# Row tiles on the first load queue, four instruction orders laid out anew, narrower dummy matmuls, and one tile's q/k split on GpSimd

### Which function is being tuned?

```python
# x: (8, 512, 128); 16 query heads, 4 key heads, head size 8; hidden 384
def ffn(x, w_gate, w_up, w_down):            # int weights times 1/127
    return (silu(x @ w_gate.T) * (x @ w_up.T)) @ w_down.T

def attn(x, ...):
    q, k, v = x @ Wq + bq, x @ Wk + bk, x @ Wv + bv
    logits = einsum('bghnd,bmhd->bghnm', q / 8 ** 0.5, k)       # causal mask
    out = einsum('bghnm,bmhd->bghnd', softmax(logits), v)
    return (layernorm(out) * ln_g + ln_b) @ Wo + bo

x = x + 0.5 * ffn(layernorm(x), ...)
x = x + attn(layernorm(x), ...)
x = x + 0.5 * ffn(layernorm(x), ...)
```

### What was edited?

SyncE issues one load of tiles 2 and 3 together as its second load, in front of the weights; tile 1 stays the only load of ScalarE. The dummy matmuls have 128 columns in place of 256, and there are 40 in place of 19, 32 of them ahead of the first transpose in place of 15. The steps q_split.1, q_rest.1, k_split.1 and k_rest.1 on GpSimd take the place of q_low.1 and k_low.1 on VectorE. The table load for the exponentials stands ahead of ScalarE's first copies of ln2. The load of the bias rows is 48 rows high in place of 34. The lists of all four engines are written in another order over their whole length; only their beginnings are shown.

```diff
@@ -35,64 +35,66 @@
 FFN_SCALE = {"silu": 0.5 * SILU_SCALE ** 2, "gated": 0.25 * SILU_SCALE ** 3}
 MASKED = -1e30
 BANK = 512
-WARM_COLUMNS = 256
+WARM_COLUMNS = 128
 
 
 
 PE_ORDER = """
-    warm.13/7 warm.14/7 turn.ln1.0/1 warm.15/7 warm.16/7 turn.ln1.1/0 gate.front.0/2 up.front.0/5 warm.17/7 gate.front.1/4
-    up.front.1/0 turn.ln1.2/6 down.front.0.0/5 turn.ln1.3/4 down.front.1.0/2 gate.front.2/6 up.front.2/5 gate.front.3/0
-    up.front.3/3 bias.0/4 down.front.2.0/1 turn.ln2.0/2 down.front.3.0/5 turn.ln2.1/6 k.0/1 q.0/3 k.1/4 q.1/6 v.0/2 q_spread.0/3
-    q_spread.1/0 wo_mean.0/1 turn.ln2.2/5 scores.0.2/4 scores.0.0/2 scores.0.3/3 scores.1.2/0 scores.0.1/6 turn.ln2.3/1 q.2/2
-    k.2/5 k.3/1 q.3/6 scores.1.5/2 mturn.0/4 scores.1.6/1 scores.1.3/3 scores.1.1/5 q_spread.2/0 scores.1.4/2 scores.1.7/6
-    scores.1.0/1 v.1/3 v.2/4 v.3/5 scores.2.0/2 logits.0.2/3 scores.2.9/4 mturn.1/6 scores.2.10/0 q_spread.3/2 scores.2.4/5
-    scores.2.7/1 scores.2.2/4 logits.1.3/3 logits.1.6/0 scores.2.1/6 logits.1.0/5 logits.1.1/2 logits.0.1/4 scores.2.6/3
...
+    warm.13/7 warm.14/7 warm.15/7 warm.16/7 warm.17/7 warm.18/7 warm.19/7 warm.20/7 warm.21/7 warm.22/7 warm.23/7 warm.24/7
+    warm.25/7 warm.26/7 warm.27/7 warm.28/7 warm.29/7 warm.30/7 warm.31/7 turn.ln1.0/5 warm.32/7 warm.33/7 warm.34/7 warm.35/7
+    warm.36/7 turn.ln1.1/6 gate.front.0/3 up.front.0/4 gate.front.1/0 up.front.1/2 warm.37/7 turn.ln1.2/6 down.front.0.0/5
+    turn.ln1.3/4 warm.38/7 down.front.1.0/1 gate.front.2/5 gate.front.3/6 up.front.2/2 up.front.3/3 bias.0/0 down.front.2.0/6
+    turn.ln2.0/4 down.front.3.0/2 k.0/5 turn.ln2.1/0 q.0/6 v.0/2 v.1/5 q.1/2 turn.ln2.2/6 q_spread.0/1 wo_mean.0/4 k.1/2 q.2/0
+    scores.0.0/1 scores.0.2/4 q_spread.1/6 scores.0.1/3 scores.0.3/2 k.2/1 turn.ln2.3/0 scores.1.4/5 scores.1.0/4 scores.1.2/1
+    scores.1.6/3 mturn.0/6 k.3/2 q.3/0 q_spread.2/5 logits.0.1/6 scores.1.3/0 scores.1.1/1 scores.1.5/3 logits.0.0/4 scores.1.7/2
+    scores.2.0/5 logits.0.2/0 scores.2.9/3 scores.2.4/4 scores.2.3/2 scores.2.1/1 mturn.1/0 mix.0.3 mix.0.1 v.3/6 v.2/3 mix.0.2
...
 SCALAR_ORDER = """
-    gate_weights.0 high.ln1.0 up_weights.0 high.ln1.1 silu.front.0 down_weights.0 silu.front.1 high.ln1.2 high.ln1.3 q_weights.0
-    silu.front.2 silu.front.3 bo_all.0 turned.ln2.0 turned.ln2.1 k_high.0 q_high.0 k_high.1 q_high.1 v_copy.0 spread_copy.0
-    spread_copy.1 turned.ln2.2 turned.ln2.3 q_high.2 k_high.2 k_high.3 m_rows.0 q_high.3 exp_table.0 spread_copy.2 v_copy.1
...
+    high.ln1.0 gate_weights.0 up_weights.0 high.ln1.1 silu.front.0 down_weights.0 silu.front.1 high.ln1.2 high.ln1.3 q_weights.0
+    silu.front.2 silu.front.3 exp_table.0 turned.ln2.0 bo_all.0 k_high.0 turned.ln2.1 q_high.0 v_copy.0 q_high.1 turned.ln2.2
+    v_copy.1 spread_copy.0 q_high.2 k_high.1 spread_copy.1 k_high.2 turned.ln2.3 m_rows.0 k_high.3 q_high.3 spread_copy.2 exp.0.1
...
 VECTOR_ORDER = """
-    mean.0 stats.ln1.0 aggr.ln1.0 stats.ln1.1 aggr.ln1.1 stats.ln1.2 norm.ln1.0 aggr.ln1.2 stats.ln1.3 norm.ln1.1 low.ln1.0
-    aggr.ln1.3 low.ln1.1 norm.ln1.2 heads.0 bq_scaled.0 hmul.front.0.0 norm.ln1.3 hmul.front.1.0 wo_g.0 low.ln1.2
-    residual.front.0 stats.ln2.0 low.ln1.3 aggr.ln2.0 residual.front.1 bias_high.0 stats.ln2.1 hmul.front.2.0 aggr.ln2.1
-    norm.ln2.0 hmul.front.3.0 bias_low.0 norm.ln2.1 residual.front.2 stats.ln2.2 residual.front.3 aggr.ln2.2 stats.ln2.3 k_low.0
-    aggr.ln2.3 q_low.0 k_low.1 q_low.1 norm.ln2.2 wo_centred.0 norm.ln2.3 rmax.0.0 rmax.0.2 rmax.0.1 rmax.0.3 rmax.1.2 rmax.1.5
...
+    mean.0 stats.ln1.0 aggr.ln1.0 stats.ln1.1 aggr.ln1.1 stats.ln1.2 norm.ln1.0 stats.ln1.3 aggr.ln1.2 aggr.ln1.3 norm.ln1.1
+    low.ln1.0 low.ln1.1 norm.ln1.2 bq_scaled.0 norm.ln1.3 hmul.front.0.0 bias_high.0 hmul.front.1.0 residual.front.0 low.ln1.2
+    low.ln1.3 stats.ln2.0 residual.front.1 aggr.ln2.0 stats.ln2.1 bias_low.0 aggr.ln2.1 hmul.front.2.0 norm.ln2.0 hmul.front.3.0
+    residual.front.2 heads.0 norm.ln2.1 stats.ln2.2 residual.front.3 aggr.ln2.2 stats.ln2.3 k_low.0 aggr.ln2.3 q_low.0 norm.ln2.2
+    wo_g.0 wo_centred.0 rmax.0.0 rmax.0.2 norm.ln2.3 rmax.0.1 rmax.0.3 rmax.1.4 rmax.1.2 rmax.1.6 rmax.1.0 rmax.1.3 rmax.1.1
...
 POOL_ORDER = """
-    masks.2 masks.0 var_eps.ln1.0 power.ln1.0 var_eps.ln1.1 power.ln1.1 var_eps.ln1.2 power.ln1.2 var_eps.ln1.3 ident16.0
-    power.ln1.3 pair.0 spread.0 v_weights.0 k_weights.0 masks.1 spread.1 var_eps.ln2.0 power.ln2.0 var_eps.ln2.1 power.ln2.1
-    carry.0 carry.1 var_eps.ln2.2 power.ln2.2 var_eps.ln2.3 k_diag.0 power.ln2.3 k_diag.1 q_split.2 q_rest.2 k_split.2 k_split.3
-    k_rest.2 q_split.3 k_rest.3 carry.3 carry.2 q_rest.3 k_diag.2 k_diag.3 var_eps.inner.1 power.inner.1 var_eps.inner.0
...
+    masks.2 ident16.0 masks.0 var_eps.ln1.0 power.ln1.0 var_eps.ln1.1 power.ln1.1 var_eps.ln1.2 spread.0 power.ln1.2
+    var_eps.ln1.3 power.ln1.3 masks.1 v_weights.0 k_weights.0 pair.0 spread.1 var_eps.ln2.0 power.ln2.0 var_eps.ln2.1 power.ln2.1
+    carry.2 var_eps.ln2.2 power.ln2.2 k_diag.0 q_split.1 var_eps.ln2.3 q_rest.1 power.ln2.3 k_split.1 q_split.2 k_rest.1 q_rest.2
+    carry.1 k_diag.1 k_split.2 carry.3 k_split.3 k_rest.2 carry.0 k_rest.3 k_diag.3 q_split.3 k_diag.2 q_rest.3 var_eps.inner.1
...
@@ -116,7 +118,7 @@
 SMALL = {"bq": (0, 1), "ln_g": (1, 2), "ln_b": (2, 3), "heads": (3, 3 + H), "pair": (3 + H, 3 + H + IN_PAIR),
          "low_slot": (3 + H + IN_PAIR, 4 + H + IN_PAIR)}
 SMALLS = 4 + H + IN_PAIR
-BIAS_ROWS = KB + IN_PAIR
+BIAS_ROWS = 48
 QUARTERS = P // KB
 
 
@@ -255,7 +257,7 @@
 
         done = {kind: ctx.enter_context(nc.semaphore(f"{kind}_done")) for kind in KINDS}
         landed = {n: ctx.enter_context(nc.semaphore(f"{n}_landed")) for n in
-                  ("x0", "x1", "x2", "x3", "wg", "wu", "wd", "wq", "small", "bias", "wkv", "wo")}
+                  ("x0", "x1", "x2", "wg", "wu", "wd", "wq", "small", "bias", "wkv", "wo")}
         stored = ctx.enter_context(nc.semaphore("y_stored"))
         zeroed, ones_set, ident_built, spread_zeroed, rows_zeroed = (ctx.enter_context(nc.semaphore(n)) for n in (
             "warm_zeroed", "ones_set", "ident_built", "spread_zeroed", "rows_zeroed"))
@@ -276,6 +278,7 @@
         @block.sync
         def _(sp):
             sp.dma_start(x_rows[:, 0, :], x[0:P, :]).then_inc(landed["x0"], 16)
+            sp.dma_start(x_rows[:, 2:4, :], x[2 * P:4 * P, :].rearrange("(i p) d -> p i d", p=P)).then_inc(landed["x2"], 16)
             sp.dma_start(wg_i[:, :], wg).then_inc(landed["wg"], 16)
             sp.dma_start(wu_i[:, :], wu).then_inc(landed["wu"], 16)
             sp.dma_start(wd_i[:, :], wd).then_inc(landed["wd"], 16)
@@ -382,7 +385,7 @@
             def q_spread(i):
 
                 pe.wait_ge(*after(*rest_of("q", i)))
-                pe.wait_ge(*after("spread", 1))
+                pe.wait_ge(done["spread"], 2)
                 ps = begin("q_spread", i, known=[rest_of("q", i)])
                 for g in range(G):
                     for n in range(2):
@@ -419,7 +422,7 @@
                 t, a, z = score_parts(i)[c]
                 pe.wait_ge(*after("k_diag", a // PER_TILE))
                 pe.wait_ge(*after("spread_copy", i))
-                pe.wait_ge(*after("masks", 2))
+                pe.wait_ge(done["masks"], 3)
                 ps, n = begin("scores", i, c), ROWS * (z - a)
                 last = part(ps[:, 0:n], q_rows[:, t, :, :], k_diag[:, :, a:z, :, :], start=True)
                 if z == t + 1:
@@ -487,8 +490,6 @@
         def _(act):
             activate, copy = nc.scalar.activation, nc.scalar.copy
             act.dma_start(x_rows[:, 1, :], x[P:2 * P, :]).then_inc(landed["x1"], 16)
-            act.dma_start(x_rows[:, 2, :], x[2 * P:3 * P, :]).then_inc(landed["x2"], 16)
-            act.dma_start(x_rows[:, 3, :], x[3 * P:4 * P, :]).then_inc(landed["x3"], 16)
             nc.scalar.preload_act_table_set("silu_and_others")
 
             def gate_weights(_):
@@ -617,7 +618,7 @@
 
             def stats(name, i):
                 if name == "ln1":
-                    dve.wait_ge(*load_of(f"x{i}"))
+                    dve.wait_ge(*load_of(f"x{min(i, 2)}"))
                 else:
                     dve.wait_ge(*after(*{"ln2": ("residual", "front"), "inner": ("attend",), "ln3": ("x_att",)}[name], i))
                 return v.bn_stats(ln[name]["bn"][:, i, :], source[name](i))
```

More of the change, by code:

```diff
@@ new lines @@
+    mix.0.0 scores.2.6/0 scores.2.10/2 logits.1.5/4 scores.2.5/6 logits.1.6/1 scores.2.8/3 q_spread.3/5 scores.2.7/0 scores.2.2/4
+    logits.1.4/2 logits.1.0/1 scores.2.11/6 scores.3.1/4 logits.1.1/3 scores.3.12/0 scores.3.8/5 logits.1.2/1 scores.3.2/2
+    scores.3.14/6 scores.3.5/3 logits.1.3/0 mturn.2/1 mix.1.0 mix.1.4 mix.1.7 mix.1.2 mix.1.5 mix.1.3 mix.1.1 mix.1.6 oturn.0/0
+    logits.2.0/1 scores.3.13/3 logits.2.3/4 scores.3.0/5 logits.2.5/6 scores.3.3/2 logits.2.6/1 scores.3.11/3 scores.3.7/0
@@ new lines @@
+    logits.2.10/4 logits.2.4/6 logits.2.1/5 scores.3.15/3 scores.3.6/2 logits.2.9/1 scores.3.10/4 logits.2.7/0 scores.3.4/6
```

(53 more changed lines are left out.)

### What did one profiled run look like?

The page is one execution under the profiler, slowest core; times in us unless marked ns, Lnnn a source line. Parts: engine busy times, 40 slices in busy tenths (PEclk is TensorE's granted clock), DMA queues, the critical chain, the costliest instruction groups (busy, mean ns, idle before and its releaser), DMA issues.

```text
span 66.5 us, 2148 instructions; the slowest of 8 cores (64.7 to 66.5 us)
## 1 busy us (share of the span) xinstructions
PE 58.8 (88%) x769; PEld 43.4 (65%) x769; DVE 47.9 (72%) x145; ACT 41.3 (62%) x94; POOL 25.9 (39%) x69
## 2 busy tenths in 40 slices
PE   2971499999999999999999999997999998997950
PEld 1731299989788767565685454973773994895930
DVE  4343476888869999999999999920657235998740
ACT  0603564352965697889816999354999974766400
POOL 2873494167795899900000000400082920431000
PEclk9999955999999999999999999999999999999999
DMA  0768500000000000000000000000000000000121
GB/s 0 174 121 194 149 9 0 0 0 5 10 0 0 0 0 20 0 0 0 0 10 0 0 0 0 10 0 0 10 0 0 0 10 0 0 0 0 48 80 39
DMA packets 2206, 1.48 MB, mean 22 GB/s; under 512 B 498, under 2 KB 2196, under 8 KB 2196
## 3 DMA queue, kind: packets, MB, share of 16 engines
q1 hardware_dynamic: 1764, 1.14, 7.4%
q10 hardware_dynamic: 432, 0.20, 1.1%
HBM read 1.07 MB, written 0.26 MB: 20 GB/s over the span
## 4 chain that ended last, share of the span: by engine, by line
PE 76%; DMA 8%; DVE 8%; issue 2%; ACTq 1%; ACT 1%
PE banks L303 71%; DMA x_rows<-x 8%; PE banks L335 4%; PE banks L473 2%; DVE q_parts L666 1%; DVE ln_bn L623 1%; DVE ln_xn L632 1%; DVE k_rows L674 1%; DVE back_hu L655 1%; DVE back_h L644 1%; ACTq L490 1%; ACTq L489 1%; ACT mixed L566 1%; DVE x_att L704 1%; DVE y L660 0%
## 5 line engine op out<-in xcount | busy, mean ns | idle before, releaser
L680 DVE TENSOR_REDUCE m_part<-banks 128x4 f16<-128x512 f32 (+3 forms) x36 | 20.2, 619 | 0.3
L562 ACT ACTIVATE probs<-banks 128x512 f32<-128x512 f32 x36 | 18.6, 618 | 1.2 <-PE banks L303 1.1
L303 PE MATMUL banks<-k_diag,q_rows 128*128 128x512 f16 (+3 forms) x40 | 11.4, 348 | 0.0
L303 PE MATMUL banks<-q_rows,k_diag 128*128 128x512 f16 (+1 forms) x40 | 11.3, 357 | 0.0
L781 POOL TENSOR_SCALAR inner_var<-inner_mv 128x1 f32<-128x1 f32 x4 | 0.9, 222 | 22.8 <-DVE inner_mv L627 22.8
L303 PE MATMUL banks<-probs,v_diag 128*32 128x128 f32 (+1 forms) x320 | 9.1, 263 | 0.5 <-issue 0.4
L303 PEld LDWEIGHTS banks<-probs,v_diag 128*32 128x32 f32 x320 | 8.0, 109 | 1.5 <-issue 0.8
L785 POOL TENSOR_TENSOR ln_rstd<-ln_var,neg_half 128x1 f32<-128x1 f32 x12 | 6.8, 566 | 0.7
L303 PEld LDWEIGHTS banks<-k_diag,q_rows 128*128 128x128 f16 x40 | 3.7, 97 | 3.9 <-issue 1.1
L335 PE MATMUL banks<-ident,ln_xn 128*128 128x128 f32 x12 | 3.5, 303 | 3.1 <-DVE ln_xn L632 3.1
L781 POOL TENSOR_SCALAR ln_var<-ln_mv 128x1 f32<-128x1 f32 x12 | 2.8, 238 | 8.1 <-DVE ln_mv L627 8.1
(11 more groups left out here) (113 smaller groups left out, 123.9 us busy)
## 6 DMA issues: line engine op xcount, KB each, us to landing
out<-y SPq DMA_DIRECT2D x4, 64.0 KB, 2.0
x_rows<-x ACTq DMA_DIRECT2D x3, 64.0 KB, 4.4
wg_i<-wg SPq DMA_DIRECT2D x1, 192.0 KB, 4.2
wu_i<-wu SPq DMA_DIRECT2D x1, 192.0 KB, 4.9
wd_i<-wd SPq DMA_DIRECT2D x1, 192.0 KB, 5.6
x_rows<-x SPq DMA_DIRECT2D x1, 64.0 KB, 2.2
wq_f<-wq SPq DMA_DIRECT2D x1, 64.0 KB, 5.3
wo_f<-wo SPq DMA_DIRECT2D x1, 64.0 KB, 4.8
```

The costliest lines, as they stand in the source:

```text
L303: return mm(ps, w, x, start=start, stop=True, skip_group_check=True)
L562: return activate(probs[i][:, e, :], bank("logits", i, e), ACT.Exp)
L680: return v.tensor_reduce(o, bank("scores", i, c)[:, 0:ROWS * (z - a)].rearrange("p (a u b k) -> p a b u k", a=PAIRS, b=IN_PAIR, k=KB), AX. ...
```

### How fast was the old version?

| | |
|---|---|
| time of the slowest core, median of 3 | 68.7 us (68.5 to 68.91) |
| the profiled execution: its time, its span on core 5 | 68.28 us, 66.5 us |
| spans of cores 0 to 7 | 64.7, 64.9, 65.6, 65.5, 64.9, 66.5, 65.7, 66.1 us |
| granted TensorE clock of cores 0 to 7 | 1.000, 1.000, 0.974, 1.000, 1.000, 0.972, 0.996, 0.974 |
| busy, core 5 | TensorE 58.8, weight load 43.4, VectorE 47.9, ScalarE 41.3, GpSimd 25.9 us |
| VectorE busy from 30 to 40 us | 9.80 us |
| issue and first use of tile 0 | 0.80, 3.05 us |
| issue and first use of tile 1 | 0.79, 3.88 us |
| first use of tile 2, of tile 3 | 5.65, 7.18 us |
| issue of the gate weights, their cast begins | 1.23, 5.46 us |
| the up weights' cast, the down weights' cast begins | 6.83, 9.12 us |
| first gate matmul begins | 7.98 us |

### What was expected?

The prediction took the row load on the other queue to bound the start; 68.7 less 1.3 for the earlier start and 0.5 for the spared slow clock gave 66.9 us, range 65.8 to 68.3.

### What happened to the run time?

Change in run time: -3.2%.

The changed kernel takes 66.62 us (median of 4, 66.13 to 66.70) against 68.69 us (4 runs, 68.50 to 68.91): a ratio of 0.9683, 95% interval 0.9627 to 0.9739. That is 2.07 us less. The profiled execution took 66.13 us; its cores span 63.4 to 64.4 us, and the lowest granted clock of a core is 0.996, where three cores stood at 0.972 to 0.974 before. Ratios and intervals here are taken from undisturbed executions alone, medians from all.

A forecast was written before the change was run, and what follows sets the result against it.

The forecast's parts named there:

- The load as the bound of the start: Kernel start: tile 3's load, 5.44 us from issue, holds VectorE's first low part and so the first gate matmul at 7.98.
- The landing: Kernel start: tiles 2 and 3 land near 4.4 us, first gate matmul near 6.3 to 6.5, about 1.3 us gained.
- The spared slow clock: TensorE early on: shorter pauses spare part of the slow clock, granted at 0.81 and 0.85 between 5 and 15 us; 0.5 us.
- Dummies of half the width in twice the number as neutral: TensorE's dummy matmuls: halving their width and doubling their number changes nothing in the time.
- The work behind moves as a block: Work after the start: TensorE hardly pauses from 12 to 55 us, so it moves forward together and keeps most of the gain.
- The low parts of tile 1 on GpSimd as plus or minus 0.3 us: Two VectorE steps of 0.28 and 0.36 us move to GpSimd, with longer chain but later use: plus or minus 0.3 us.

### Why was the prediction right, and where a step of it was not?

The forecast was 66.9 us, and 66.62 us was measured. The main cause is what happens ahead of and in the first feed-forward matmuls. With the load of row tiles 2 and 3 moved in front of the weights, TensorE begins the gate matmuls 0.95 us earlier (6.76 instead of 7.71 us, mean of eight cores). With the dummies that fill TensorE up to the data, it then runs them at full pace on six of eight cores. With the two loads put back alone, and every new order kept, the kernel took 68.87 us, no better than the 68.47 us of the old kernel beside it. With eight dummies taken out of the changed kernel it took 67.64 us.

- **The load as the bound of the start: right.** The forecast held that VectorE could make the first low part only behind the statistics of tile 3, whose load took 5.44 us from issue and was first used at 7.18. The first gate matmul moved from 7.71 to 6.76 us, as the mean of eight cores. With the load order changed alone in the old kernel it came at 6.84, and the kernel took 67.6 us. The way to it was read a little wrong. On the slowest old core the low part was done at 7.92, and the gate matmul began at 7.98, right behind the second transpose, which had waited 0.93 us for the second normalisation; that stood behind the same statistics. On three other old cores nothing was waited for ahead of the second transpose, and it was tile 2's load, ahead of the first, that held them. The Trainium skill, "DMA: Bandwidth & Descriptors", section "Issuing engines are not separate DMA queues", says that loads issued from different engines run on the same 16 DMA engines and interleave. The trace fits: tile 3, on ScalarE's queue, landed after 5.44 us beside the weights of the other queue, and tiles 2 and 3 together, in front of the weights, after 3.81 us.
- **The landing was put too early.** Tiles 2 and 3 were to land near 4.4 us and the first gate matmul was to start at 6.3 to 6.5. On the slowest core they landed at 5.04, and the first transpose came at 5.75 instead of near 5.0. Two transposes and five dummies at the slow pace then filled the time up to the first gate matmul at 7.07. On six cores the wait ahead of the first gate matmul (0.16 to 0.90 us) is ended by ScalarE's cast of the gate weights: on two of them it had waited for these weights to land, behind the rows, and on four it stood in ScalarE's new list behind the first high part. The path gained 0.95 us at this point and not 1.3.
- **The spared slow clock: right in kind and in size, but seen by the wrong record.** 0.5 us were counted from the low granted clock of the slowest core. It was not all: on all eight old cores 15 to 24 of the 48 gate and up matmuls followed each other at 0.107 us, also where the granted clock reads 1.000; after the change six cores have none. From the first gate matmul to the end of the up matmuls it took 5.19 instead of 5.71 us on average, 0.52 us less, and with the earlier start this part ends 1.47 us earlier. Which of the two levels holds (1.2 or 2.4 GHz) is read from that spacing.
- **Dummies of half the width in twice the number as neutral: this step failed as far as their number goes.** They fill 3.60 instead of 3.38 us ahead of the first transpose. With eight of the 32 taken away, the first gate matmul stayed at 6.75 us, all eight cores fell to the slow pace, the gate and up matmuls grew from 5.19 to 6.11 us, and the kernel took 67.64 us: 1.0 us for 0.86 us of filling. With 256 columns and the same filling it took 67.47 us, with half of the cores slow for 17 to 23 matmuls; what the width has to do with it is open. Old dummies with the new load order left seven of eight cores slow. No run has the new dummies in the old lists, so how much of the pace comes from the dummies and how much from the lists is open too.
- **The work behind moves as a block: right.** From the end of the up matmuls to the last result the time is 49.72 to 49.82 us after and 49.95 to 50.52 before, on all cores.
- **The low parts of tile 1 on GpSimd as plus or minus 0.3 us: not refuted, and not measured by itself.** Put back on VectorE at one place of the new list, they made that block 1.3 us longer, as their waits of 0.51 and 0.82 us stood in front of the first row maxima. But the old kernel had them on VectorE at another place, and its block was only 0.23 us longer than the new one on most cores, with everything else that changed.
- **The end of the lists: missed altogether.** Nothing was counted for it. From the last attention matmul to the last result it took 9.54 us before and takes 9.11 after. With the last steps of tile 3 alone in the old order, the block grew by 0.39 us and the kernel took 67.19 us. The middle of the new lists gives back a part of it: from the first query matmul to the first score matmul it is 3.36 us instead of 2.98, and up to the last attention matmul the block is 0.20 us longer.

That the sum came so close is in part luck. It had 0.35 us too much for the start, about the right size for the pace (0.5 against 0.52) and nothing for the block, which became 0.35 us shorter on average. For the old slowest core the gain is 1.39 us at the end of the up matmuls (13.97 to 12.58) and 0.77 in the block (50.52 to 49.75), 2.16 in the records beside 2.07 us measured. Of these 0.77 us only 0.23 lie between most old cores and the new ones. The other 0.54 us was a longer attention on that one core, in the same code; why it was longer is open. The place of the table load and the height of the bias load were not run by themselves.

### What carries over to other kernels?

When a kernel starts in waits for loads, look at which landing holds the in-order engine's first product, and then at the spacing of the first real matmuls, since a slow pace in them can cost half as much again as the later start (here 0.52 beside 0.95 us). A filler in front of a load-bound start is worth a run of its own: eight short dummies were worth 1.0 us here. At the end, look at what stands in front of the last product of an in-order engine: the old order of the last steps on three engines, with an independent result in front of that product, cost 0.39 us here.

### What was not expected of the hardware?

The granted clock of the records reads 1.000 on cores whose matmuls of 128 columns start 0.107 us apart; whether the engine runs at half pace is thus to be read from the starts. With the loads put back, the two slowest cores (67.3 and 67.6 us) had a mean granted clock of 1.000 and 24 slow matmuls of 48 each. The Trainium skill, "TensorE: Matmul & The Clock Gate", section "Wait — 56ns, not 53.3ns?", gives 106.7 ns between starts for 128 columns while cold and 55.6 ns once warm. The trace agrees, with 0.107 and 0.055 us. The same page, section "Seeing it yourself", warns that the recorded clock events have been observed to be unreliable; the rows above agree.

The pace after a given pause is not the same each time, so the pause ahead of the first transpose does not decide it alone. In the changed kernel six cores with pauses of 0.66 us or less kept full pace, and two with 0.73 and 0.91 us did not. In the kernel with the old last steps, whose code up to the up matmuls is the same, five cores kept pace after pauses of at most 0.57 us and three fell after 0.70, 1.13 and 1.19 us. Elsewhere it is less clean. With dummies of 256 columns a core was slow after 0.41 us and another fast after 0.72. With tile 1's low parts back on VectorE, again with the same code up to there, cores were slow after 0.19, 0.42 and 0.47 us. With the load order changed alone in the old kernel, they were slow after 0.36, 0.57 and 0.64 us, and four cores lost the full pace only after 6 to 12 gate and up matmuls had run at it. What else decides is open. A single execution of such a start says little: the averages of all cores, and the block behind the up matmuls, which repeats within 0.1 us over the cores of most of these kernels, say more.
